# Attention with row maxima in pairs of PSUM banks, three score banks, and values of two key tiles in a row

## What was changed

The ring of the maxima has four banks instead of three, and is filled and freed two banks at a time: one vector instruction takes the maxima of both banks of a pair. The scores have three banks instead of four, used in turn. The value matmuls of two key tiles follow each other, after the scores of every second key tile, and ORDER groups maxima and scores by two.

```diff
@@ -1058,7 +1058,7 @@
 class Ring:
 
-    BANKS = 3
+    BANKS, PAIR = 4, 2
     def __init__(self):
         self.n = 0
@@ -1066,6 +1066,9 @@
     def next(self):
         n, self.n = self.n, self.n + 1
         return n, n % self.BANKS
+
+    def pairs(self):
+        return self.n // self.PAIR
 
 def project_heads(nc, m, to, tile, alone):
@@ -1105,8 +1108,12 @@
     PROBS = 8
+    VALUE_TILES = 2
+
     MAXIMA, SCORES, VALUES = "MSV"
-    ORDER = "MSSMSMSMV"
+    ORDER = "MMSSMMSSV"
+
+    SCORE_BANKS = 3
     LEAD_TURN = 4
@@ -1136,8 +1143,8 @@
 
         ps = ctx.enter_context(nc.psum_tensor("ps", [P, 8, 512], F32))
-        ps_s = ps[:, 0:4]
-        ps_o, ps_b = ps[:, 4], ps[:, 5:5 + Ring.BANKS]
+        ps_s = ps[:, 0:SCORE_BANKS]
+        ps_o, ps_b = ps[:, SCORE_BANKS], ps[:, SCORE_BANKS + 1:SCORE_BANKS + 1 + Ring.BANKS]
         ps_p = ps_b.rearrange("p r (t d) -> p r t d", d=D)
         ps_T = ps[:, 0:4].rearrange("p (r k) t -> p r k t", k=KD)
         ps_v = ps[:, 0:2].rearrange("p r (j d) -> p r j d", j=2)
@@ -1258,7 +1265,8 @@
                             if g * KT + kt >= PROBS // DUO:
                                 act.wait_ge(pv_done, g * KT + kt + 1 - PROBS // DUO)
-                            nc.scalar.activation(probs[(DUO * kt + c // 2) % PROBS][:, c % 2 * 512:(c % 2 + 1) * 512], ps_s[:, c], ACT.Exp,
+                            bank = ((g * KT + kt) * 4 + c) % SCORE_BANKS
+                            nc.scalar.activation(probs[(DUO * kt + c // 2) % PROBS][:, c % 2 * 512:(c % 2 + 1) * 512], ps_s[:, bank], ACT.Exp,
                                                  scale=float(DH) ** -0.5).then_inc(exped, 1)
             @block.vector
@@ -1272,15 +1280,17 @@
                         dve.wait_ge(low, n - 1)
                     nc.vector.tensor_tensor(rest[:, n % 2], ps_job(n), parts[n % PART_RING][0][:], ALU.subtract).then_inc(rested, 1)
-                def unit(g, k):
-                    n, bank = ring.next()
-                    qt, kb = unit_of(g, k)
-                    dve.wait_ge(bank_full, n + 1)
-                    nc.vector.tensor_reduce(mx[:, g % SLOTS, kb, qt:qt + 1], ps_b[:, bank, :], AX.X, ALU.max).then_inc(bank_free, 1)
+                def pair(g, k):
+
+                    (n, bank), _ = ring.next(), ring.next()
+                    (qt, kb), (other, _) = unit_of(g, k), unit_of(g, k + 1)
+                    to = mx[:, g % SLOTS, kb:kb + 2, qt] if other == qt else mx[:, g % SLOTS, kb, qt:qt + 2]
+                    dve.wait_ge(bank_full, n + Ring.PAIR)
+                    nc.vector.tensor_reduce(to, ps_b[:, bank:bank + Ring.PAIR, :], AX.X, ALU.max).then_inc(bank_free, 1)
                 def minus_max(g):
-                    dve.wait_ge(bank_free, ring.n)
+                    dve.wait_ge(bank_free, ring.pairs())
                     if g >= 1:
                         dve.wait_ge(m.neg_step, g * NEG_STEPS)
                     nc.vector.tensor_reduce(m.neg[:], mx[:, g % SLOTS].rearrange("p k t -> p t k"), AX.X, ALU.max, negate=True).then_inc(m.neg_ready, 1)
@@ -1302,22 +1312,22 @@
                 last.then_inc(m.y_ready, 1)
                 for n in range(2, EARLY):
                     rest_of(n)
-                for k in range(UNITS):
-                    unit(0, k)
+                for k in range(0, UNITS, Ring.PAIR):
+                    pair(0, k)
                 minus_max(0)
-                for k in range(LEAD):
+                for k in range(0, LEAD, Ring.PAIR):
                     if k == LEAD_TURN:
                         turn_neg(0)
-                    unit(1, k)
+                    pair(1, k)
                 for g in range(ND):
                     for kt in range(KT):
-                        for j in range(4):
+                        for j in range(0, 4, Ring.PAIR):
                             k = LEAD + 4 * kt + j
                             if k < UNITS and g + 1 < ND:
-                                unit(g + 1, k)
+                                pair(g + 1, k)
                             if k >= UNITS and g + 2 < ND:
-                                unit(g + 2, k - UNITS)
-                            if kt == TURN_AT and j == 1 and g + 1 < ND:
+                                pair(g + 2, k - UNITS)
+                            if kt == TURN_AT and j == 0 and g + 1 < ND:
                                 turn_neg(g + 1)
                             if (kt, j) in NORMALISE_AT and g >= 1:
                                 Normaliser(nc, m, ps_o, g - 1).step(dve, NORMALISE_AT[kt, j])
@@ -1375,13 +1385,14 @@
                     if g == 0 and k % (DUO * CHUNK) == 0:
                         pe.wait_ge(q0_loaded[qt // CHUNK % OWN], 16 * len(Q_LOADS))
                         pe.wait_ge(k0_loaded[kb], 16 * len(K_LOADS))
-                    if n >= Ring.BANKS:
-                        pe.wait_ge(bank_free, n + 1 - Ring.BANKS)
+                    if n >= Ring.BANKS and n % Ring.PAIR == 0:
+                        pe.wait_ge(bank_free, (n - Ring.BANKS) // Ring.PAIR + 1)
                     at = qt // NQ * S + kb * 512
                     nc.tensor.matmul(ps_b[:, bank, :], Q[g % SLOTS][0:PRODUCTS, qt * P:(qt + 1) * P],
                                      K[g % SLOTS][0:PRODUCTS, at:at + 512], start=True, stop=True).then_inc(bank_full, 1)
                 def values(g, kt):
+
                     pe.wait_ge(exped, (g * KT + kt + 1) * 4)
                     if kt == 0 and g >= 1:
                         pe.wait_ge(m.o_kept, g)
@@ -1395,7 +1406,7 @@
                     if i == 0:
                         pe.wait_ge(m.out_moved, (ND - 1) * OUT_MOVES * 16)
-                        pe.wait_ge(bank_free, ring.n)
+                        pe.wait_ge(bank_free, ring.pairs())
                     for t in range(2):
                         last = project_heads(nc, m, ps_p[:, i, t, :], 2 * i + t, True)
                     last.then_inc(projected, 1)
@@ -1435,8 +1446,9 @@
                         for kind in ORDER:
                             if kind == VALUES:
-                                if g * KT + kt >= 1:
-                                    values(*divmod(g * KT + kt - 1, KT))
+                                if kt % VALUE_TILES == 0 and g * KT + kt >= VALUE_TILES:
+                                    for tile in range(g * KT + kt - VALUE_TILES, g * KT + kt):
+                                        values(*divmod(tile, KT))
                                 continue
                             c = count[kind]
                             count[kind] += 1
@@ -1448,14 +1460,16 @@
                                     unit(g + 2, k - UNITS)
                                 continue
                             e = c // 2
-                            if g * KT + kt >= 1:
-
-                                pe.wait_ge(exped, (g * KT + kt - 1) * 4 + c + 1)
-                            nc.tensor.matmul(ps_s[:, c], K[g % SLOTS][:, e * S + kt * P:e * S + (kt + 1) * P],
+                            n = (g * KT + kt) * 4 + c
+                            if n >= SCORE_BANKS:
+
+                                pe.wait_ge(exped, n + 1 - SCORE_BANKS)
+                            nc.tensor.matmul(ps_s[:, n % SCORE_BANKS], K[g % SLOTS][:, e * S + kt * P:e * S + (kt + 1) * P],
                                              Q[g % SLOTS][:, c * 512:(c + 1) * 512], start=True, stop=True).then_inc(scored, 1)
                         if g == ND - 1 and kt in PROJECT_AT:
                             project_early(PROJECT_AT.index(kt))
-                values(ND - 1, KT - 1)
+                for kt in range(KT - VALUE_TILES, KT):
+                    values(ND - 1, kt)
 
 class Merge(Lead):

```

## The program it belongs to

```python
x = x + 0.5 * ffn(layernorm(x))         # FP4-rounded weights and activations, 256 -> 704 -> 256
x = x + attn(layernorm(x))
x = x + 0.5 * ffn(layernorm(x))
# x is (4, 2048, 256) f32

def attn(x):                            # 16 heads of 16
    q, k, v = qkv[:, :, 0], qkv[:, :, 1], qkv[:, :, 2]
    scores = jnp.einsum('bihd,bjhd->bhij', q, k) * 16 ** -0.5
    weights = jax.nn.softmax(scores, axis=-1)
    attn = jnp.einsum('bhij,bjhd->bhid', weights, v)
    return jnp.einsum('btf,ef->bte', concat, w_out)
```

## The kernel as it stood

| | |
|---|---|
| time, median of 3 runs | 714.42 us (713.96 to 714.66) |
| span of the profiled execution, slowest core | 736.5 us (cores 730.4 to 736.5) |
| TensorE matmuls busy | 675.0 us, 92% |
| VectorE busy | 576.0 us, 78% |
| ScalarE busy | 409.2 us, 56% |
| mean granted TensorE clock, core 7 | 0.917 |
| L1279 row maxima, 128x512 f32, x512 | 323.7 us, mean 682 ns |
| L1381 matmuls for the maxima, x512 | 196.4 us, mean 394 ns |
| L1454 matmuls for the scores, x512 | 169.0 us, mean 383 ns |
| L1261 exponentials, x512 | 264.0 us (132.2 + 131.8), mean 604 ns |
| L1389 value matmuls, x1024 records | 136.4 us (68.2 + 68.2), mean about 605 ns |

### Profiler output for the unedited kernel

How to read it: one execution, slowest core, us unless ns; L and a number is a source line. 1 busy time by engine, 2 the same in 40 slices (tenths; PEclk the granted TensorE clock), 3 DMA queues, 4 the chain that set the end, 5 groups by cost and what they waited for, 6 DMA issues and landing times. The chain is left out here.

```text
span 736.5 us, 9503 instructions; the slowest of 8 cores (730.4 to 736.5 us)
## 1 busy us (share of the span) xinstructions
PE 675.0 (92%) x3152; PEld 316.0 (43%) x3152; DVE 576.0 (78%) x1059; ACT 409.2 (56%) x785; POOL 140.9 (19%) x152
## 2 busy tenths in 40 slices
PE   0568999999989799999999999999999999878997
PEld 0435666666753462233332323232323222255675
DVE  5998777787636889899999999999999941188973
ACT  2545333334354421777777777777777789734431
POOL 2574344444214500000000000000000000013321
PEclk9687888888888995999999999999999999978999
DMA  8100000000005650003021030300300000000001
GB/s 238 51 0 5 1 0 1 0 2 0 1 2 144 164 143 4 1 2 65 8 51 23 2 66 6 59 16 2 70 2 2 8 2 8 0 1 1 1 15 43
DMA packets 16657, 22.28 MB, mean 30 GB/s; under 512 B 4128, under 2 KB 12448, under 8 KB 16352
## 3 DMA queue, kind: packets, MB, share of 16 engines
q1 hardware_dynamic: 16608, 21.67, 11.6%
HBM read 14.75 MB, written 5.77 MB: 28 GB/s over the span
## 5 line engine op out<-in xcount | busy, mean ns | idle before, releaser
L1279 DVE TENSOR_REDUCE row_max<-ps 128x1 f32<-128x512 f32 x512 | 323.7, 682 | 33.0 <-PE ps L1381 32.2
L1381 PE MATMUL ps<-K,Q 96*128 96x512 bf16 x512 | 196.4, 394 | 4.0 <-DVE row_max L1279 1.7
L1454 PE MATMUL ps<-Q,K 99*128 99x512 bf16 x512 | 169.0, 383 | 0.6 <-DMA Q<-neg_turned 0.6
L1261 ACT ACTIVATE y<-ps 128x512 f32<-128x512 f32 x256 | 132.2, 604 | 58.1 <-PE ps L1454 58.1
L1261 ACT ACTIVATE yT<-ps 128x512 f32<-128x512 f32 x256 | 131.8, 604 | 44.3 <-PE ps L1454 44.3
L905 PE MATMUL ps_gu_f<-w_ffn,zT_f 128*128 128x352 f32 x384 | 139.3, 523 | 1.8 <-ACT zT_f L701 0.9
L1381 PEld LDWEIGHTS ps<-K,Q 96*128 96x128 bf16 x512 | 50.1, 98 | 154.5 <-DVE row_max L1279 94.6
L905 PEld LDWEIGHTS ps_gu_f<-w_ffn,zT_f 128*128 128x128 f32 x384 | 81.8, 219 | 47.2 <-issue 6.5
L1454 PEld LDWEIGHTS ps<-Q,K 99*128 99x128 bf16 x512 | 49.1, 99 | 62.8 <-ACT y L1261 10.1
L1389 PE MATMUL ps<-yT,V 128*32 128x512 f32 x512 | 68.2, 605 | 0.5 <-ACT yT L1261 0.5
L1389 PE MATMUL ps<-y,V 128*32 128x512 f32 x512 | 68.2, 604 | 0.0
(11 more groups left out here) (128 smaller groups left out, 610.1 us busy)
## 6 DMA issues: line engine op xcount, KB each, us to landing
k_parts<-qk_part SPq DMA_DIRECT2D x24, 128.0 KB
K<-k_parts SPq DMA_DIRECT2D x7, 384.0 KB, 5.9
x_res<-in_x SPq DMA_DIRECT2D x2, 1024.0 KB, 11.0
K<-k_parts SPq DMA_DIRECT2D x7, 256.0 KB, 6.5
q_parts<-qk_part SPq DMA_DIRECT2D x12, 128.0 KB
Q<-q_parts SPq DMA_DIRECT2D x7, 192.0 KB, 3.3
out<-x_res SPq DMA_DIRECT2D x4, 256.0 KB, 2.0
Q<-q_parts SPq DMA_DIRECT2D x7, 128.0 KB, 2.4
```

Of the source, the lines that this page charges most:

```text
L1261: nc.scalar.activation(probs[(DUO * kt + c // 2) % PROBS][:, c % 2 * 512:(c % 2 + 1) * 512], ps_s[:, c], ACT.Exp, scale=float(DH) ** -0.5) ...
L1279: nc.vector.tensor_reduce(mx[:, g % SLOTS, kb, qt:qt + 1], ps_b[:, bank, :], AX.X, ALU.max).then_inc(bank_free, 1)
L1381: nc.tensor.matmul(ps_b[:, bank, :], Q[g % SLOTS][0:PRODUCTS, qt * P:(qt + 1) * P], K[g % SLOTS][0:PRODUCTS, at:at + 512], start=True, sto ...
L1454: nc.tensor.matmul(ps_s[:, c], K[g % SLOTS][:, e * S + kt * P:e * S + (kt + 1) * P], Q[g % SLOTS][:, c * 512:(c + 1) * 512], start=True, s ...
```

## A guess before measuring

The prediction took TensorE to bound the attention stage, with VectorE nearly as full. Its terms, 12 for tiles with maxima, 4 for VectorE's other steps, 11 for the last 20 tiles, less 1, made 26 us more: 740 us, range 724 to 752.

## On the chip

The kernel now needs 3.7% more time.

The changed kernel takes 741.14 us (739.73 to 742.06, 4 runs) against 714.34 us (713.96 to 714.66) before: the ratio is 1.037, interval 1.0355 to 1.0392, so 26.8 us slower.

A forecast was written before the change was run, and what follows sets the result against it.

The forecast's parts named there:

- one small gain: Before the main loop, where maxima are made ahead: cheaper maxima in pairs save about 1 us.
- Tiles with maxima: Main loop: two tiles take 5.9 us, 0.22 more, as the fourth pair is filled late; about 12 us over 54.
- VectorE's normalising and turning steps: Main loop: these steps on VectorE now push pairs late too, costing about 4 us.
- The forecast without any wait: Rival for the main loop: banks suffice, TensorE never waits, 0.28 us per two tiles saved, about 699 us; faster 0.07.
- Tiles without maxima: Last 20 key tiles: three score banks don't last ScalarE through the value burst; 1.15 us per two tiles, about 11 us.
- Where maxima are made ahead: Before the main loop: VectorE is the limit only near the end, and pairs save about 1 us.

## Afterwards

### Why the prediction was right

The forecast was 740 us, 724 to 752, and slower with a chance of 0.91; measured were 741.14 us against 714.34. Its path held, but the near hit in the number owes something to luck: errors in the sizes of its terms cancelled, and one small gain did not show.

**The main cause.** Taking the value matmuls of two key tiles in a row holds TensorE for 1.85 us at a stretch. VectorE and ScalarE empty the banks they have, then idle, and after it TensorE has to wait for them. In the kernel before, with only this altered, the time rose to 1.0246 of before, some 17.6 of the 26.8 us. In the changed kernel, with the values put back after each tile, it fell from 741 to some 725 us. Three score banks instead of four, with nothing else altered, cost some 6.9 us, all of it in the last 20 tiles. With the burst and the three banks each measured alone, 24.5 us are told; what is left falls to the pairs and to how the parts act together, which was not run by itself.

**Tiles with maxima.** The forecast was that two tiles take 5.9 us, since the fourth pair can be filled only when two reductions have ended, 3.04 us after the values; that would cost 12 us, and VectorE's normalising and turning steps 4 more. Two tiles took 5.88 us and the fill came at 3.06. From the first exponential to the last maximum the kernel grew by 14.6 us (core 7, from 307.6 to 322.2). With a quarter of each maximum's columns left out the growth was gone, and two tiles took 5.65 us, as against 5.68 in the kernel before: it had come from VectorE's time for the pairs. Some waits on the three score banks remain there, and use up what TensorE saves by the merge. The two terms missed in opposite ways. Two tiles grew by 0.20, not 0.22, which makes 10.8 over 54 rounds and not 12. VectorE's other steps cost more than the 4 forecast: once a duo two rounds took 6.49 and 6.21 us instead of 5.88, 0.94 more, 5.6 for six of them. And the pairs are not needed for this: with single maxima and the values by two, such rounds make up some 6 of the 12.4 us lost.

The forecast without any wait, 5.40 us for two tiles, rests on matmuls 0.215 us apart. In the trace it read they were 0.219 apart (seven steps from 401.54 to 403.07), which makes some 5.44. Its 0.635 for a maximum is likewise four in 2.54 us divided by four; back to back they start 0.61 apart (eight in 4.93 us, the last of them 0.69), and pairs 1.14 where it had 1.17.

**Tiles without maxima.** The forecast was 1.15 us more for two tiles, as three score banks don't last ScalarE through the burst, 11 us in all. Two tiles took 5.21 us and the last 20 tiles together grew by 12.3 us. The term was slightly undersized: before, two such tiles took 3.94 us, not 4.1, as the starts of two value blocks show that have one between them (core 7 of the kernel before):

```profile
634.55 1.06 PE L1389 MATMUL ps<-yT,V 128*32 128x512 f32 x8
...
638.48 1.07 PE L1389 MATMUL ps<-y,V 128*32 128x512 f32 x8
```

Exponentials follow each other at 0.49 us (four last 2.06 us, of which the last alone 0.60) and not at 0.515, the figure that came of dividing a group's time by its count. The forecast also tied the loss to the burst alone. Three score banks with single value blocks cost 7.6 us here, since the fourth score waits for the first exponential in every tile, and the values by two with four score banks cost 6.7; together they cost less than their sum.

**Where maxima are made ahead.** The forecast was about 1 us gained from the cheaper pairs. From the first maximum to the first exponential it was 57.0 us before and 56.6 after on core 0, and 57.1 in a kernel with single maxima and three score banks. The cores of one execution differ there by over 3 us, and the clock before was lower in part of it, so a gain of 1 us is neither seen nor excluded.

**What the change gains.** TensorE does save something: two value blocks take 1.85 us together where one takes 1.00. And VectorE saves part of an instruction for each pair: pairs start 1.14 us apart back to back, and two single maxima take 1.21. Neither reached the end. The first is eaten by the waits that it causes. The second does count here, as the shorter maxima show, but a pair's later start and release use it up: the values by two took 5.79 us for two tiles with single maxima, and 5.88 with pairs and three score banks.

The Trainium skill, page VectorE: DVE Perf Modes, section on the TRN2 errata, has 120 cycles and one per column for a VectorE read of PSUM, at 0.96 GHz: by it, as an estimate, 658 ns for 512 columns and 1192 for 1024. This trace agrees within 4% (682 and 1215).

**The pace of the bf16 matmuls.** Back to back they start 0.215 to 0.22 us apart at a granted clock of 1.00. The Trainium skill, page TensorE: Matmul & The Clock Gate, section Back-to-back issue gap, has N/2.4 + 2.5 ns, 216 ns for 512 columns, and this trace agrees within 2%. The same section has about 131 ns as the sustained pace at 512 columns; here, with a weight load for each matmul, that isn't reached anywhere, and the measured pace decides.

### What to carry to other kernels

When one engine feeds two others through small rings, the longest stretch in which it feeds nobody matters as much as its total work: compare that stretch with the reader's time per bank times the banks of the ring, and count the latency from the end of the stretch to the reader's start (0.65 us here for a pair, 0.42 for a single bank). A merge of two blocks that saves 0.25 us on the bounding engine (0.10 for the switch, 0.15 as the second block takes 0.85 instead of 1.00) cost 0.45 in waits here, as two tiles grew by 0.20. And a bank is worth what its reader makes of it: the fourth score bank was worth nothing where ScalarE had slack, and 7.6 us in the last 20 tiles, where ScalarE set the pace. For the distance of instructions that overlap take their starts, and not a group's time divided by its count.

### What the runs showed of the hardware

Two blocks of four value matmuls in strips of 32 columns, issued without a break, take 1.85 us where one takes 1.00, so the second adds 0.85. One vector maximum over two whole PSUM banks, with two results per partition, takes 1215 ns, against 953 ns for 768 columns in two banks and 682 ns for 512 in one: by the first and the last, 1.04 ns per column with some 0.15 us fixed. From the start of a matmul of 512 columns to the start of the instruction that reads its bank it is 0.42 us, for VectorE (401.54 to 401.96) and for ScalarE (401.76 to 402.18).
